# Part of the cross-attention key copies issued during self-attention, and one weight split held until the first gates are done

### Which function is being tuned?

```python
x = x + attn(layernorm(x))            # sliding window 64, 16 query heads, 4 key heads of 128
x = x + xattn(layernorm(x), ctx)      # 16 heads of 16; 1344 text and 257 image keys,
                                      # k = rms_norm(ctx @ Wk + b) * w, two softmaxes whose outputs are summed
x = x + moe(layernorm(x))             # softmax router, best 2 of 8 experts, gates renormalised,
                                      # sum_i gate_i * (silu(h @ Wg[i]) * (h @ Wu[i])) @ Wd[i]
```

### What does the change do?

For head groups 0 to 2, the first 768 keys (chunks 0 to 2) are copied by new events `ke.0` to `ke.2`, placed after the last query projections and well before `krow` and `kd`; the later `kd` copies the other 833 keys. Group 3 is copied whole, as before. This makes 49 transfers of 28. The fifth weight split waits in addition for `gates.0`. The third `ks` waits for the last transposes of the values, whose place it overwrites.

```diff
+EARLY = 3
+EARLY_KEYS = CHUNKS[EARLY - 1][1] * P
+EARLY_GROUPS = 3
+KEY_COPIES = [NPART * (2 if g < EARLY_GROUPS else 1) for g in range(NG)]
...
-sq.10 kt.2 sc.3 aq.3 kp.2 sq.11 sq.12 aq.4 kind aq.5 s.0 aq.6 aq.7 kt.3 sc.4 s.1 e.0 sc.5 ks.3 n.0 e.1 kp.3 s.2 kt.4 e.2 t.0 n.1 s.3
+sq.10 kt.2 sc.3 aq.3 kp.2 sq.11 sq.12 aq.4 kind aq.5 s.0 aq.6 aq.7 ke.0 kt.3 sc.4 ke.1 s.1 e.0 ke.2 sc.5 ks.3 n.0 e.1 kp.3 s.2 kt.4
...
+            def copy_keys(g, keys):
+                half, r = divmod(g, 2)
+                for i, (pk, _) in enumerate(PARTS):
+                    sp.dma_start(KS[half][XD * i:XD * (i + 1), r, :, keys], kp[64 * r:64 * r + 64, pk, half, keys]).then_inc(ks_loaded[g], 16)
...
                 elif kind_ == "kd":
                     g = arg[0]
-                    half, r = divmod(g, 2)
                     wait_front_done()
-                    for i, (pk, _) in enumerate(PARTS):
-                        sp.dma_start(KS[half][XD * i:XD * (i + 1), r, :, :], kp[64 * r:64 * r + 64, pk, half, :]).then_inc(ks_loaded[g], 16)
+                    copy_keys(g, slice(EARLY_KEYS if g < EARLY_GROUPS else 0, NKEY))
+                elif kind_ == "ke":
+                    g = arg[0]
+                    wait_all_read(sp, [("kv", t) for t in range(KT_TILES)])
+                    wait_all_read(sp, [("ak", k) for k in range(HKV)])
+                    if g == 2:
+                        wait_all_read(sp, [("aq", k) for k in range(HQ // 2)])
+                    sp.wait_ge(k_split, EARLY)
+                    copy_keys(g, slice(0, EARLY_KEYS))
...
-                            sp.wait_ge(ks_loaded[g], 16 * NPART)
+                            sp.wait_ge(ks_loaded[g], 16 * KEY_COPIES[g])
...
-                        pe.wait_ge(ks_loaded[g], 16 * NPART)
+                        pe.wait_ge(ks_loaded[g], 16 * KEY_COPIES[g])
...
+                    if j == KW_RING - 1:
+                        wait_full(dve, "vt", 1)
...
-                    link(dve.tensor_scalar(gate[:, t, :], gate[:, t, :], top[:, t:t + 1], None, ALU.mult))
+                    dve.tensor_scalar(gate[:, t, :], gate[:, t, :], top[:, t:t + 1], None, ALU.mult).then_inc(gated, 1)
+                    dve.wait_ge(gated, t + 1)
...
+                        if ex == W_OWN:
+                            pool.wait_ge(gated, 1)
                         if ex >= W_OWN:
                             wait_full(pool, "st", STEPS * (NPH - 2) - 1)
```

More of the change, by code:

```diff
@@ L130 @@
 sq.6 aq.1 vt.0 kv.7 ct.5 kv.8 sc.1 kv.9 ct.6 sq.7 kr.1 ks.0 kt.0 kv.10 sq.8 kp.0 kt.1 sq.9 kp.1 aq.2 sc.2 ks.1 vt.1 kv.11 kv.12 ks.2
-sq.10 kt.2 sc.3 aq.3 kp.2 sq.11 sq.12 aq.4 kind aq.5 s.0 aq.6 aq.7 kt.3 sc.4 s.1 e.0 sc.5 ks.3 n.0 e.1 kp.3 s.2 kt.4 e.2 t.0 n.1 s.3
-sc.6 t.1 n.2 kt.5 e.3 ks.4 ks.5 s.4 t.2 e.4 v.0 krow kd.0 kd.1 v.1 n.3 s.5 kp.4 v.2 kt.6 t.3 kp.5 o.0.0 e.5 n.4 t.4 n.5 ks.6 v.3
-kp.6 kd.2 s.6 o.0.1 v.4 o.0.2 e.6 o.0.3 x1.0 s.7 xb.0 t.5 n.6 e.7 t.6 xa.0 xT.0 n.7 v.5 v.6 q.0 qsq.0 t.7 o.1.0 qr.0 v.7 o.1.1
@@ new lines @@
+e.2 t.0 n.1 s.3 sc.6 t.1 n.2 kt.5 e.3 ks.4 ks.5 s.4 t.2 e.4 v.0 krow kd.0 kd.1 v.1 n.3 s.5 kp.4 v.2 kt.6 t.3 kp.5 o.0.0 e.5 n.4 t.4
+n.5 ks.6 v.3 kp.6 kd.2 s.6 o.0.1 v.4 o.0.2 e.6 o.0.3 x1.0 s.7 xb.0 t.5 n.6 e.7 t.6 xa.0 xT.0 n.7 v.5 v.6 q.0 qsq.0 t.7 o.1.0 qr.0
+v.7 o.1.1 qx.0.0 o.1.2 mx.0.0.0 mx.0.0.1 mx.0.0.2 o.1.3 mx.0.0.3 x1.1 mx.0.1.0 mx.0.1.1 qx.0.1 mx.0.1.2 mx.0.1.3 mx.0.2.0 xa.1
+mx.0.2.1 xT.1 mx.0.2.2 kd.3 mx.0.2.3 mx.0.3.0 mx.0.3.1 mx.0.3.2 q.1 mx.0.3.3 mred.0 qsq.1 mx.1.0.0 wd.0 mx.1.0.1 mput.0 mx.1.0.2
@@ new lines @@
+mx.1.0.3 mx.1.1.0 st.0 st.1 wd.1 qr.1 mx.1.1.1 mx.1.1.2 st.2 mx.1.1.3 pv.0 xb.1 pv.1 mx.1.2.0 st.3 mx.1.2.1 mx.1.2.2 pv.2 st.4 wrd
+mx.1.2.3 qx.0.2 st.5 mx.1.3.0 mx.1.3.1 mx.1.3.2 pv.3 mx.1.3.3 mx.2.0.0 qx.0.3 mred.1 st.6 wd.2 mx.2.0.1 pv.4 mx.2.0.2 mput.1 pv.5
+mx.2.0.3 ws.0 st.7 mx.2.1.0 oev.0 st.8 pv.6 mx.2.1.1 mx.2.1.2 st.9 pv.7 st.10 mx.2.1.3 mx.2.2.0 pv.8 mx.2.2.1 pv.9 mx.2.2.2 st.11
+ws.1 mx.2.2.3 mx.2.3.0 mx.2.3.1 mx.2.3.2 pv.10 mx.2.3.3 pv.11 st.12 mred.2 mx.3.0.0 st.13 mx.3.0.1 wd.3 pv.12 mput.2 mx.3.0.2 pv.13
@@ new lines @@
+st.14 oev.1 mx.3.0.3 otr.0 mx.3.1.0 st.15 mx.3.1.1 qx.1.0 st.16 mx.3.1.2 pv.14 otr.1 mx.3.1.3 mx.3.2.0 st.17 mx.3.2.1 pv.15 pv.16
+wd.4 mx.3.2.2 mx.3.2.3 ws.2 wr st.18 mx.3.3.0 mx.3.3.1 st.19 mx.3.3.2 pv.17 mx.3.3.3 pv.18 mred.3 mx.4.0.0 st.20 pv.19 mput.3
+mx.4.0.1 mx.4.0.2 mx.4.0.3 st.21 st.22 pv.20 oev.2 mx.4.1.0 mx.4.1.1 mx.4.1.2 st.23 qx.1.1 pv.21 mx.4.1.3 pv.22 mx.4.2.0 st.24
+mx.4.2.1 st.25 mx.4.2.2 mx.4.2.3 pv.23 mx.4.3.0 pv.24 mx.4.3.1 mx.4.3.2 ws.3 mx.4.3.3 st.26 pv.25 qx.1.2 mred.4 mx.5.0.0 mx.5.0.1
@@ new lines @@
+st.27 pv.26 mput.4 mx.5.0.2 mx.5.0.3 oev.3 pv.27 st.28 mx.5.1.0 otr.2 mx.5.1.1 st.29 mx.5.1.2 pv.28 mx.5.1.3 st.30 mx.5.2.0 pv.29
+mx.5.2.1 otr.3 st.31 mx.5.2.2 st.32 mx.5.2.3 pv.30 atr.0 mx.5.3.0 pv.31 mx.5.3.1 mx.5.3.2 wd.5 oproj.0 mx.5.3.3 st.33 mx.6.0.0 st.34
+mred.5 mx.6.0.1 pv.32 mx.6.0.2 mput.5 pv.33 mx.6.0.3 mx.6.1.0 oev.4 st.35 mx.6.1.1 pv.34 mx.6.1.2 qx.1.3 mx.6.1.3 ln3.0 st.36
+mx.6.2.0 st.37 otr.4 mx.6.2.1 pv.35 pv.36 cT.0 st.38 st.39 mx.6.2.2 pv.37 mx.6.2.3 router.0 mx.6.3.0 st.40 mx.6.3.1 mx.6.3.2 pv.38
@@ new lines @@
+mx.6.3.3 mx.7.0.0 st.41 mred.6 mx.7.0.1 mx.7.0.2 pv.39 mput.6 pv.40 gates.0 mx.7.0.3 oev.5 pv.41 st.42 st.43 mx.7.1.0 mx.7.1.1 st.44
+pv.42 mx.7.1.2 pv.43 mx.7.1.3 mx.7.2.0 mx.7.2.1 pv.44 mx.7.2.2 mx.7.2.3 mx.7.3.0 st.45 mx.7.3.1 st.46 mx.7.3.2 mx.7.3.3 st.47 pv.45
+mred.7 otr.5 mput.7 st.48 wd.6 ws.4 pv.46 st.49 pv.47 oev.6 pv.48 st.50 st.51 pv.49 ws.5 st.52 pv.50 pv.51 st.53 st.54 pv.52 otr.6
+st.55 g.0 ws.6 oev.7 pv.53 pv.54 pv.55 g.1 ht.0 ws.7 otr.7 g.2 ht.1 d.0.0 atr.1 g.3 wd.7 ht.2 oproj.1 ln3.1 d.0.1 g.4 d.0.2 g.5 ht.3
@@ L154 @@
+cT.1 g.6 d.0.3 ht.4 router.1 ht.5 g.7 ht.6 d.0.4 gates.1 g.8 d.0.5 ht.7 d.0.6 g.9 g.10 ht.8 ht.9 d.0.7 g.11 g.12 ht.10 d.1.0 d.1.1
+ht.11 g.13 d.1.2 ht.12 g.14 ht.13 d.1.3 g.15 d.1.4 ht.14 d.1.5 ht.15 d.1.6 d.1.7 sum.0 sum.1
 """
@@ L352, in decoder_layer @@
         stored = sem("stored")
+        gated = sem("gated")
         block = ctx.enter_context(nc.Block())
```

### What did one profiled run look like?

The page is one execution under the profiler, slowest core; times in us unless marked ns, Lnnn a source line. Parts: engine busy times, 40 slices in busy tenths (PEclk is TensorE's granted clock), DMA queues, the critical chain, the costliest instruction groups (busy, mean ns, idle before and its releaser), DMA issues.

```text
span 269.6 us, 5637 instructions; the slowest of 8 cores (264.3 to 269.6 us)
## 1 busy us (share of the span) xinstructions
PE 233.5 (87%) x2213; PEld 168.2 (62%) x2216; DVE 164.4 (61%) x396; ACT 129.3 (48%) x276; POOL 65.0 (24%) x89
## 2 busy tenths in 40 slices
PE   1679998999799978688499799999894999999995
PEld 1235773578698866335366456666552477888885
DVE  0523345745897363878178897888999821566433
ACT  3020421655886253027355746675654199536331
POOL 6000330008102032211001999000049100910000
PEclk9979999999999999979599999999998699999999
DMA  5998993000000299999948255400004400000001
GB/s 129 205 329 187 287 238 98 1 1 2 0 0 2 60 131 122 122 122 123 137 67 223 63 140 165 120 2 0 4 2 110 126 4 2 0 2 0 0 2 39
DMA packets 18720, 22.71 MB, mean 84 GB/s; under 512 B 2339, under 2 KB 15332, under 8 KB 18694
## 3 DMA queue, kind: packets, MB, share of 16 engines
q1 hardware_dynamic: 18694, 22.35, 40.3%
HBM read 16.24 MB, written 0.26 MB: 61 GB/s over the span
## 4 chain that ended last, share of the span: by engine, by line
PE 69%; DVE 16%; issue 4%; DMA 4%; ACT 2%; POOL 1%; SPq 1%; DVEq 0%; ACTq 0%; POOLq 0%
PE psum L484 13%; PE psum L677 9%; PE psum L592 9%; PE psum L489 8%; PE psum L635 7%; PE psum L658 7%; DVE xmax L1043 6%; PE psum L572 4%; DMA ks_made<-in_L_xattn_v_b 4%; PE psum L545 2%; PE psum L562 2%; ACT ctxk L855 2%; PE psum L733 1%; PE psum L616 1%; DVE attn L1060 1%
## 5 line engine op out<-in xcount | busy, mean ns | idle before, releaser
L1043 DVE TENSOR_REDUCE xmax<-psum 128x1 f32<-128x448 f32 (+1 forms) x128 | 66.9, 568 | 18.6 <-PE psum L635 18.2
L855 ACT ACTIVATE ctxk<-psum 128x1024 f32<-128x1024 f32 (+1 forms) x56 | 51.9, 963 | 32.6 <-PE psum L658 32.1
L677 PE MATMUL psum<-ctxk,Vc 128*17 128x128 f32 (+1 forms) x896 | 35.6, 281 | 0.6 <-ACT ctxk L855 0.5
L1185 POOL TENSOR_TENSOR w3p<-w,w3p 128x512 fp32r<-128x512 f32 x24 | 29.9, 1272 | 20.1 <-ACT w3p L874 19.6
L592 PE MATMUL psum<-ks_made 128*128 128x512 f32 (+2 forms) x56 | 27.6, 667 | 5.8 <-DMA ks_made<-in_wT_v 3.7
L677 PEld LDWEIGHTS psum<-ctxk,Vc 128*17 128x17 f32 (+1 forms) x896 | 21.2, 98 | 10.7 <-issue 7.4
L635 PE MATMUL psum<-ks_wq,QS 112*128 112x448 bf16 x64 | 20.6, 359 | 5.5 <-DVE xmax L1043 5.4
L484 PE MATMUL psum<-w3p,XT 128*128 128x512 f32 x96 | 25.3, 402 | 0.0
L1180 POOL CAST w3p<-w 128x1536 fp32r<-128x1536 f32 x6 | 8.8, 1464 | 55.8 <-PE psum L658 30.5
L658 PE MATMUL psum<-QS,ks_made 114*128 114x128 bf16 (+1 forms) x208 | 16.8, 225 | 5.0 <-issue 4.8
L635 PE MATMUL psum<-ks_made,QS 112*128 112x448 bf16 x64 | 19.3, 361 | 1.8 <-DVE xmax L1043 1.0
(11 more groups left out here) (151 smaller groups left out, 370.1 us busy)
## 6 DMA issues: line engine op xcount, KB each, us to landing
ks_made<-kp SPq DMA_DIRECT2D x14, 200.1 KB, 9.7
ks_wq<-kp SPq DMA_DIRECT2D x14, 200.1 KB, 21.5
ks_wq<-in_L_attn_Wq SPq DMA_DIRECT2D x4, 512.0 KB, 12.0
wo<-in_L_attn_Wo SPq DMA_DIRECT2D x1, 2048.0 KB, 13.5
w<-in_L_ffn_Wg SPq DMA_DIRECT2D x8, 256.0 KB, 3.0
w<-in_L_ffn_Wu SPq DMA_DIRECT2D x8, 256.0 KB, 3.7
w<-in_L_ffn_Wd SPq DMA_DIRECT2D x8, 256.0 KB, 5.0
ctxk<-in_ctx SPq DMA_DIRECT2D x1, 768.0 KB, 11.2
```

The lines of the kernel that those rows point to most:

```text
L677: mm = pe.matmul(O[32 * h:32 * h + VW, v // (MIX + 1), :], Vc[0:kn, v, HH * g + h, :], PX[0:kn, s % XP_RING, i, h * P:(h + 1) * P], start= ...
L855: act.activation(PX[0:kn, s % XP_RING, 0:len(tiles), :], psum[0:kn, b:b + len(tiles), :], ACT.Exp, scale=float(XD) ** -0.5).then_inc(done, 1)
L1043: dve.tensor_reduce(xmax[:, ph, SCORE_SLOT[c], h:h + 1], src[:, 0:MAX_CHUNKS[c][1]], X_AXIS, ALU.max).then_inc(done, 1)
L1185: ins = pool.tensor_tensor(w3p[ex][:, 1, j, :, :], w3[:, ex % W_RAW, j, :, :], w3p[ex][:, 0, j, :, :].bitcast(F32), ALU.subtract)
```

### What were the times without the change?

| | us |
|---|---|
| median of 3 runs (range) | 272.81 (272.79 to 274.82) |
| the profiled execution: its own time | 271.84 |
| its span, slowest core (core 2); all cores | 269.6; 264.3 to 269.6 |
| core 2, first key copy issued | 89.5 |
| core 2, first expert load issued (all copies landed) | 139.9 |
| core 2, first weight split on GpSimd starts | 147.4 |

### What was expected?

TensorE was taken to bound the kernel (87% busy), nearly every hole in it ending up in the time. 272.8 - 5 (gates) - 2 (TensorE's stop) = 265.8 us, range 262.5 to 269.5.

### Faster or slower?

The kernel now needs 5.2% less time.

The changed kernel took 259.31 us (median of 4 runs, 258.42 to 260.49) against 273.14 us for the kernel before (4 runs, 272.79 to 274.82): a ratio of 0.948, 95% interval 0.941 to 0.955, so 13.8 us or 5.2% faster. The forecast was 265.8 us, 262.5 to 269.5. The profiled execution took 259.93 us, with spans of 253.0 to 258.1 us (264.3 to 269.6 before).

A forecast was written before the change was run, and what follows sets the result against it.

The forecast's parts named there:

- The fifth split held until the first gates are done: At the first gates: nine small VectorE operations beside GpSimd's split, 6.8 us against 2.0; holding it saves about 5 us.
- the later split runs only beside maxima: Fifth split, some 5 us later: the maxima beside it read PSUM and keep their 0.51 us.
- TensorE's stop with no semaphore to wait for: Inside a row of like matmuls, during the key copies: a 4.8 us stop, 1.8 to 4.2 on other cores; 2 us counted.
- Splits moved earlier: Named only as a risk: they fall on the query chain, helping give back all 7 us and more, 274 us.
- The way to the other side: 21 more issues of up to 1.05 us delay the key rows, early traffic stops TensorE: 274 us; slower 0.03.

### Why was the prediction right in two causes, missed a third and was short in size?

The kernel went from 273.1 to 259.3 us, 13.8 us, where 7 were forecast: 5 for the gates, 2 for a stop of TensorE, nothing for the third gain. The stretches named here run between the eight marks at which VectorE has the maxima of a cross-attention phase, as medians over the cores.

**The fifth split held until the first gates are done.** Forecast: 4.8 us off VectorE, about 5 us off the end. The cause is right: while GpSimd's fifth weight split ran, nine small VectorE operations took 6.8 us, and 2.0 us without it. The gain was 6.3 us in the stretch that holds the gates, 16.7 to 10.4 us on the median core, and was gone (16.2 us) when the split's wait for the gates alone was removed. The term was too small by 1.3 us. It was taken from the nine operations; a tenth, the maxima's copy to bf16 just ahead of them, fell from 0.86 to 0.18 us as well, and the clock, 0.50 for 4.5 us behind TensorE's wait, was counted at next to nothing. These are that copy before and after (core 2):

```profile
199.95 0.86 DVE L1049 TENSOR_SCALAR qparts<-xmax 128x8 bf16<-128x8 f32 x1
...
216.57 0.19 DVE L1049 TENSOR_SCALAR qparts<-xmax 128x8 bf16<-128x8 f32 x1
```

```profile
190.99 0.18 DVE L1068 TENSOR_SCALAR qparts<-xmax 128x8 bf16<-128x8 f32 x1
...
201.45 0.87 DVE L1068 TENSOR_SCALAR qparts<-xmax 128x8 bf16<-128x8 f32 x1
```

The second line of each shows a cost that the prediction missed. It had said that the later split runs only beside maxima, which read PSUM and keep their time. They did (0.50 us each), but the last maxima's copy now falls under the split, on all eight cores, and TensorE waits 0.6 us for it on core 2. The part behind the last mark takes 53.8 us or more in every kernel with the wait, 53.1 us in the two without.

The Trainium skill, "SBUF — State Buffer", section "SBUF: two separate sides", says that VectorE and GpSimd share a port pair as an exclusive lock held for a whole instruction, against VectorE operations with two SBUF inputs, where GpSimd reads SBUF, or in a two-port mode. The traces agree in the main: of the gates' five operations with two SBUF inputs three lasted 1.2 to 1.4 us, about one GpSimd operation's length (1.24 us), one 1.00 and the first 0.43 us, and a reduction between them 0.22 us.

**TensorE's stop with no semaphore to wait for.** Forecast: 2 us, as the expert loads would move into the gap and slower cores had the shorter stop. This is the step that failed most: the term was mis-sized. The copies of the cross-attention keys, which ran to 139.9 us, stopped TensorE for 1.8 to 4.8 us, at one of two fixed places in its program or at both, and the clock was granted at 0.50 (1.2 GHz) for 3.4 us from about then on, on core 2 for 6.8 us. With 36% of their bytes moved ahead of 88 us the copies ended near 120 us and the stop vanished on every core. The stretch that held it fell by 3.9 us on the median core and by 6.2 us on the worst. The mistake was to read the shortest stop (1.8 us) as the price: the price is the stop and the half-clock period behind it. Two of the slow cores had short stops (1.8 and 2.3 us), but the slowest, core 2, had the longest, 4.8 us.

The cause is the traffic. With all keys copied a second time, so that traffic ran until 137 us, the stop was back on all eight cores, the stretch took 15.2 us and the kernel 265.1; with the traffic gone and the expert loads held back to 132.6 us the stretch was 11.4 us and the kernel 259.2 to 261.4. So earlier weights have no part in it, and expert loads in the gap did no harm.

What TensorE lacked was its instructions. They come in 16 KB packets of a DMA queue of their own. On the 17 profiled cores that stopped at the first place the packet began to move when TensorE was 0 to 41 instructions short of that place, on the 27 that ran on, 189 to 237; each stop ended 1.3 to 2.0 us after the packet had come. The Trainium skill, "Runtime: NRT & Kernel Launch", section "Instruction fetch mechanics", tells of instructions fetched in blocks of 16 KiB by a DMA queue, the cost mostly hidden. The traces agree on the blocks (18 packets of 16 KB in a queue of the kind "instruction"), and here the cost was not hidden.

**Splits moved earlier.** Forecast: no gain, at worst harm to the query chain. This step failed too. The expert loads wait for the last key copy, so they moved up with it. The first splits now start at 125.6 us on core 2 instead of 147.4, and GpSimd is free when VectorE sums the attention outputs: 0.22 us each instead of up to 1.51, and 12.3 us for that stretch instead of 13.8. Holding the loads back to 132.6 us brought 13.3. The earlier splits cost 0.3 to 0.4 us in the stretch before.

**The sum.** 3.9 + 1.5 + 6.3, less 1.0 for two stretches that grew and plus 1.0 for an earlier first mark, is 11.7 us against the 12.2 by which the median core's span fell (the parts are medians of their own). The earlier first mark lies within what it varies by from core to core (116 to 123 us) and is not shown to come from the change. The measured time, that of the slowest core, fell by 13.8 us. That is more than on the median core, as the slowest core before was the one with the longest stop; how much of the rest is chance is open (between the two profiled executions the slowest core's span fell by 11.5 us).

**The way to the other side**, more transfers delaying the key rows, was not seen: the 21 early issues took 0.64 us each (13.4 us in all on core 2, not up to 1.05 each), ended before the key rows' transfer was issued (77.8 against 85.0 us), and under the early traffic TensorE had no stop.

### What carries over to other kernels?

A stop of TensorE inside a row of like matmuls, with no semaphore and full DMA queues, is worth clearing by moving bulk copies to where the queues idle; count it with the low-clock period behind it, on the worst core, and look whether a packet of instructions lands just before the stop ends. When a GpSimd job reads and writes SBUF, list the small VectorE operations beside it that work from SBUF to SBUF: here they took 0.8 to 1.4 us instead of about 0.2, so a short critical chain of them should run first. Then list what the job runs beside in its new place. Judge two changes that each act on some cores by a mark common to all cores; the slowest core's time need not add.

### What did the runs show of the hardware?

- The key copies, from SBUF to SBUF in rows of 1.5 to 3.2 KB, moved 119 to 128 GB/s with the 16 DMA engines busy (kernel before, core 2: 119 GB/s from 90 to 120 us at a share of 0.95, 128 from 120 to 135 at 1.05), while expert loads from HBM reached 223 GB/s in one slice there, at a share of 0.8. Such copies fill the engines at about half the rate: 3.6 MB took the 30 us from 90 to 120 us.
- The same traffic early, just as dense (core 2 after, 72 to 80 us: 129 GB/s, share 1.11), stopped TensorE nowhere. One packet of its instructions fell due there, at 81 to 86 us. It came at the same place in the program as in the kernel before (TensorE's instruction 701 to 707), also on cores 4 and 7, where the copies were still running. TensorE ran 177 matmuls in the 30 us from 60 to 90 us, where the stretch of the stop, free of it, has 309 in 20 us (120 to 140 us); whether it is this lower rate that spares it was not tried.
